# Normalising x on VectorE tile by tile, and rotating one tile of the first queries ahead, in an attention and feed-forward layer on eight cores

**Profile.** The page is one execution under the profiler, slowest core; times in us unless marked ns, Lnnn a source line. Parts: engine busy times, 40 slices in busy tenths (PEclk is TensorE's granted clock), DMA queues, the critical chain, the costliest instruction groups (busy, mean ns, idle before and its releaser), DMA issues.

```text
span 172.1 us, 2795 instructions; the slowest of 8 cores (166.6 to 172.1 us)
## 1 busy us (share of the span) xinstructions
PE 150.4 (87%) x1026; PEld 96.6 (56%) x1030; DVE 98.4 (57%) x181; ACT 89.5 (52%) x163; POOL 61.4 (36%) x68
## 2 busy tenths in 40 slices
PE   4949996999867699997895999989889998999984
PEld 3835654565533557474474564456346766767662
DVE  0454249804998923766842638888864844483420
ACT  2071504025669631519777459985867543455510
POOL 3220030009999950199920099992000130000000
PEclk9996999579999999999999999999999999999999
DMA  4899999600289060000000000000000000000001
GB/s 120 197 289 307 235 306 296 177 14 0 40 204 298 11 244 4 0 2 0 0 4 0 0 4 0 0 0 0 0 0 4 0 0 6 0 2 4 0 27 34
DMA packets 11197, 12.17 MB, mean 71 GB/s; under 512 B 3760, under 2 KB 9648, under 8 KB 11056
## 3 DMA queue, kind: packets, MB, share of 16 engines
q1 hardware_dynamic: 11184, 12.00, 24.7%
HBM read 11.21 MB, written 0.26 MB: 67 GB/s over the span
## 4 chain that ended last, share of the span: by engine, by line
PE 64%; ACT 10%; POOL 8%; issue 7%; DVE 6%; DMA 3%; SPq 0%; POOLq 0%; DVEq 0%; ACTq 0%
PE psum L886 56%; PE psum L1081 6%; DMA x_sb<-in_x 3%; POOL small L430 2%; ACT p_sb L589 2%; POOL q_swap L312 1%; POOL q_swap L311 1%; POOL q L314 1%; POOL q L313 1%; ACT gelu_win L601 1%; DVE small L772 1%; ACT x_sb L524 1%; ACT w_t L558 1%; ACT pt L329 1%; ACT x_sb L531 1%
## 5 line engine op out<-in xcount | busy, mean ns | idle before, releaser
L886 PE MATMUL psum<-keys,q 128*128 128x512 f32 (+3 forms) x96 | 38.7, 518 | 0.9 <-POOL q L314 0.5
L763 DVE TENSOR_REDUCE small<-psum 128x1 f32<-128x512 f32 (+7 forms) x32 | 23.1, 751 | 25.6 <-PE psum L886 25.4
L589 ACT ACTIVATE p_sb<-psum,small 128x512 f32<-128x512 f32 (+7 forms) x32 | 23.5, 741 | 2.4 <-DVE small L763 2.4
L329 ACT ACTIVATE pt<-psum 128x512 f32<-128x512 f32 x24 | 13.9, 594 | 20.7 <-PE psum L1081 15.4
L772 DVE TENSOR_REDUCE small<-gelu_win 128x1 f32<-128x1024 f32 x16 | 19.0, 1216 | 9.0 <-ACT gelu_win L601 9.0
L1081 PE MATMUL psum<-identf,p_sb 128*128 128x128 f32 x144 | 19.5, 276 | 3.5 <-ACT p_sb L589 3.5
L886 PEld LDWEIGHTS psum<-keys,q 128*128 128x128 f32 x96 | 15.1, 193 | 11.0 <-issue 8.5
L601 ACT ACTIVATE gelu_win<-psum,small 128x1024 f32<-128x1024 f32 x16 | 18.6, 1201 | 4.9 <-PE psum L886 4.4
L1081 PEld LDWEIGHTS psum<-identf,p_sb 128*128 128x128 f32 x144 | 15.9, 141 | 8.7 <-ACT p_sb L589 6.2
L886 PE MATMUL psum<-pt,kv_tok 128*64 128x128 f32 x288 | 17.8, 275 | 0.0
L311 POOL TENSOR_TENSOR q_swap<-q,sinq_sb 32x640 f32<-32x640 f32 (+1 forms) x6 | 7.9, 1322 | 25.5 <-ACT q L547 25.1
(11 more groups left out here) (108 smaller groups left out, 224.4 us busy)
## 6 DMA issues: line engine op xcount, KB each, us to landing
w_raw<-in_w SPq DMA_DIRECT2D x2, 1024.0 KB, 9.3
wo_sb<-in_w_o SPq DMA_DIRECT2D x1, 2048.0 KB, 11.6
x_sb<-in_x SPq DMA_DIRECT2D x3, 512.0 KB, 7.6
wqn<-in_wqn_t SPq DMA_DIRECT2D x4, 384.0 KB, 6.1
wq<-in_wqr SPq DMA_DIRECT2D x4, 192.0 KB, 7.4
x_sb<-in_x SPq DMA_DIRECT2D x2, 256.0 KB, 3.9
cos_sb<-in_cos_k SPq DMA_DIRECT2D x2, 256.0 KB, 6.6
sin_sb<-in_sin_k SPq DMA_DIRECT2D x2, 256.0 KB, 7.0
```

Of the source, the lines that this page charges most:

```text
L329: eng.activation(dst, src, ACT.Copy).then_inc(S[f"pt_in{k}"], 1)
L589: ins = act.activation(p_sb[m % 2][:, c0:c0 + w], s[:, c0:c0 + w], ACT.Exp, bias=sm["mcol"][:, nb:nb + 1], accum_out=sums_of(n)[:, at:at + 1])
L763: ins = dve.tensor_reduce(sm["mcol"][:, nb:nb + 1], slot[n % 2][:, c0:c0 + w], AX.X, ALU.max, negate=True)
L886: return pe.matmul(dst, lhs, rhs, start=start, stop=stop, skip_group_check=True)
```

**Timings so far.**

| | before |
|---|---|
| median of 3 runs | 174.5 us (173.25 to 174.55) |
| profiled execution, its own time | 173.88 us |
| its span, slowest core (core 2) | 172.1 us, granted clock 0.970 |
| spans of the other cores | 166.6 to 169.7 us, granted clock 0.980 to 1.000 |
| TensorE busy | 150.4 us (87%) |
| VectorE, ScalarE, GpSimd busy | 98.4, 89.5, 61.4 us |
| chain that ended last | TensorE 64%, ScalarE 10%, GpSimd 8%, VectorE 6%, DMA 3% |

**Task.**

```python
xn = layernorm(x)
kv_c = xn @ W_kv_down                       # 256 -> 64
q_c = xn @ W_q_down                         # 256 -> 192
k_nope, k_rope, v = kv_c @ W_k_nope, kv_c @ W_k_rope, kv_c @ W_v
q_nope, q_rope = q_c @ W_q_nope, q_c @ W_q_rope
q = concat(q_nope, rope(q_rope)); k = concat(k_nope, rope(k_rope))
attn = softmax(causal(q @ k.T / sqrt(192))) @ v @ W_o
def quant_linear(x, w, b):                  # int8: one scale for x, one per row of w
    qx, sx = quant(x); qw, sw = quant(w)
    return (qx @ qw.T) * (sx * sw) + b
ffn = quant_linear(gelu(quant_linear(xn, w1, b1)), w2, b2)
out = x + attn + ffn
```

**Modification.** VectorE normalises both parts of the first batch, and counts up after each tile; TensorE turns a tile as soon as it is normalised. Of the two banks of turned x ScalarE copies one and VectorE the other. Part 1 of x is loaded from ScalarE's queue, and the load of wd no longer waits for the first x. The host lays out x, x_own, wd, W_o and the tables so that each partition reads one contiguous piece, and cosines and sines come in one load. The 48 products on constants at the start become 40. VectorE rotates the first queries in three portions, tile 3 ahead, then tiles 4 to 7, then 0 to 2; fill(0) moves ahead of fold 1 and kv, and the second group's queries and fold 2 go to other banks.

```diff
-FIRST_BANKS = (5, 7, 7, 5, 6, 4, 7, 5, 6)
+FIRST_BANKS = (5, 7, 7, 5, 6, 4, 6, 4, 7)
...
             for c, done in ((slice(0, 2), S["x_first"]), (slice(2, PT), x_parts[0])):
-                sp.dma_start(x_sb[:, c, :], x_tok[:, c, :]).then_inc(done, 16)
-            load_x(1)
-            sp.wait_ge(S["x_first"], 16)
-            sp.dma_start(wd[:, :, :], wd_in.rearrange("(k p) n -> p k n", p=P)).then_inc(S["wd_in"], 16)
+                sp.dma_start(x_sb[:, c, :], x[:, c, :]).then_inc(done, 16)
+            sp.dma_start(wd[:, :, :], wd_in).then_inc(S["wd_in"], 16)
             sp.dma_start(wk_sb[:, :, :], wk_t).then_inc(S["wk_in"], 16)
             load_wqn(0)
...
+            act.dma_start(x_sb[:, PT:2 * PT, :], x[:, PT:2 * PT, :]).then_inc(x_parts[1], 16)
+
             def turned_x(t):
-                for k in range(2):
-                    act.wait_ge(S["xt_psum"], 2 * t + k + 1)
-                    act.activation(xt[:, k, t * CH:(t + 1) * CH], bank[2 * t + k], ACT.Copy).then_inc(S["xt_done"], 1)
+                act.wait_ge(S["xt_psum"], t + 1)
+                act.activation(xt[:, 0, t * CH:(t + 1) * CH], bank[2 * t], ACT.Copy).then_inc(S["xt_done"], 1)
...
-            layernorm(0)
             turned_x(0)
             down(0)
             turned_x(1)
...
-            def shift():
-                dve.wait_ge(S["rstd_done"], 1)
-                dve.scalar_tensor_tensor(out=sm["shift"][:, 0:PT], in0=mv[:, 0:PT, 0], scalar=-1.0, in1=sm["rstd"][:, 0:PT],
-                                         op0=ALU.mult, op1=ALU.mult).then_inc(S["shift_done"], 1)
-
             def layernorm(t):
                 dve.wait_ge(S["rstd_done"], t + 1)
                 for k in range(PT * t, PT * t + PT):
-                    ins = dve.tensor_scalar(x_sb[:, k, :], x_sb[:, k, :], mv[:, k, 0:1], sm["rstd"][:, k:k + 1],
-                                            ALU.subtract, ALU.mult)
-                ins.then_inc(S["xn_done"], 1)
+                    dve.tensor_scalar(x_sb[:, k, :], x_sb[:, k, :], mv[:, k, 0:1], sm["rstd"][:, k:k + 1],
+                                      ALU.subtract, ALU.mult).then_inc(S["xn_done"], 1)
+
+            def turned_x(t):
+                dve.wait_ge(S["xt_psum"], t + 1)
+                dve.tensor_copy(xt[:, 1, t * CH:(t + 1) * CH], bank[2 * t + 1]).then_inc(S["xt_dve"], 1)
...
             statistics(0)
-            shift()
+            layernorm(0)
+            turned_x(0)
             statistics(1)
+            down_copies(0)
             layernorm(1)
-            down_copies(0)
+            turned_x(1)
             down_copies(1)
...
-            def rotate_parts(odd):
-
+                dst = kt_b[:, c] if k else kt_a[h][:, :]
+                dve.tensor_tensor(dst, bank[2 * h + k], tab[:, h, k, :], ALU.mult).then_inc(S["kr_prod"], 1)
+
+            def rotate_parts(odd, tiles):
+
+                ts, nt = slice(tiles.start, tiles.stop), len(tiles)
                 i = JOB_AT["query", (0, odd)]
-                src = job_bank(i).rearrange("p (h i t) -> p h i t", h=2, t=OT)
-                dst, swap = (t[:, :, odd::2, :].rearrange("p i h t -> p h i t") for t in (q[0], q_swap))
+                src = job_bank(i).rearrange("p (h i t) -> p h i t", h=2, t=OT)[:, :, ts]
+                dst, swap = (t[:, ts, odd::2, :].rearrange("p i h t -> p h i t") for t in (q[0], q_swap))
                 upper, lower, rows = slice(0, ROPE // 2), slice(ROPE // 2, ROPE), slice(0, ROPE)
 
                 def table(tab, rows):
                     n = rows.stop - rows.start
-                    return tab[rows, :].rearrange("p (i t) -> p i t", t=OT).unsqueeze(1).broadcast_to([n, 2, NT, OT])
+                    return tab[rows, :].rearrange("p (i t) -> p i t", t=OT)[:, ts].unsqueeze(1).broadcast_to([n, 2, nt, OT])
 
                 dve.wait_ge(S["job_full"], i + 1)
                 dve.tensor_tensor(swap[upper], src[lower], table(sinq_sb, lower), ALU.mult)
                 dve.tensor_tensor(swap[lower], src[upper], table(sinq_sb, upper), ALU.mult).then_inc(S["q0_parts"], 1)
-                dve.tensor_tensor(dst[rows], src[rows], table(cosq_sb, rows), ALU.mult).then_inc(used(i), 1)
+                ins = dve.tensor_tensor(dst[rows], src[rows], table(cosq_sb, rows), ALU.mult)
+                if tiles.start == 0:
+                    ins.then_inc(used(i), 1)
+                    wait_used(dve, i)
+                else:
+                    ins.then_inc(S["q0_parts"], 1)
...
+            def rotate_first(tiles, parts):
+                for odd in range(2):
+                    rotate_parts(odd, tiles)
+                dve.wait_ge(S["q0_parts"], parts)
+                rotate_sum(tiles)
+
             first_keys(0)
-            dve.wait_ge(S["tabq_in"], 32)
-            for odd in range(2):
-                rotate_parts(odd)
-            for odd in range(2):
-                wait_used(dve, JOB_AT["query", (0, odd)])
-            dve.wait_ge(S["q0_parts"], 2)
-            rotate_sum(range(FIRST_TILE, FIRST_TILE + 1))
+            dve.wait_ge(S["tabq_in"], 16)
+            rotate_first(range(FIRST_TILE, FIRST_TILE + 1), 4)
             first_keys(1)
-            rotate_sum(range(FIRST_TILE + 1, NT))
+            rotate_first(range(FIRST_TILE + 1, NT), 8)
             maxima(0)
-            rotate_sum(range(FIRST_TILE))
+            rotate_first(range(FIRST_TILE), 10)
...
             def turn_x(t):
-                pe.wait_ge(S["xn_done" if t else "xn_act"], 1)
-                for k in range(2):
-                    for i in range(PT):
+                for i in range(PT):
+                    pe.wait_ge(S["xn_done"], PT * t + i + 1)
+                    for k in range(2):
                         ins = pe.transpose(bank[2 * t + k][:, i * P:(i + 1) * P], x_sb[:, PT * t + i, k * P:(k + 1) * P], identf[:, :])
-                    ins.then_inc(S["xt_psum"], 1)
+                ins.then_inc(S["xt_psum"], 1)
 
             def down(t):
 
                 pe.wait_ge(S["wd_in"], 16)
-                pe.wait_ge(S["xt_done"], 2 * t + 2)
+                pe.wait_ge(S["xt_done"], t + 1)
+                pe.wait_ge(S["xt_dve"], t + 1)
...
-                    wait_used(pe, JOB_AT["kv", 0])
+                    wait_used(pe, JOB_AT["query", (1, 1)])
...
-                    wait_used(pe, JOB_AT["fold", 2])
+                    wait_used(pe, JOB_AT["query", (1, 0)])
...
-            for _ in range(48):
+            for _ in range(40):
...
             first_keys(1)
+            fill(0)
             for kind, k in (("fold", 1), ("kv", 0)):
                 job(kind, k, JOB_AT[kind, k])
-            fill(0)
             for kind, k in (("query", (1, 0)), ("query", (1, 1)), ("fold", 2)):
...
-            "x": np.concatenate([x[b][tokens], x[1 - b]]), "x_own": x[b][own], **shared,
-            "cos_k": cos_k, "sin_k": sin_k, "cos_q": cos_q, "sin_q": sin_q, "mask": mask}.items()})
+            "x": np.concatenate([x[b][tokens], x[1 - b]]).reshape(TT, P, D).transpose(1, 0, 2),
+            "x_own": x[b][own].reshape(2, P, D).transpose(1, 0, 2), **shared,
+            "tab_k": np.stack([cos_k, sin_k], axis=1).reshape(P, 2, 2, CH).transpose(0, 2, 1, 3),
+            "tab_q": np.stack([cos_q, sin_q], axis=1), "mask": mask}.items()})
```

More of the change, by code:

```diff
@@ L175, in jobs, with build @@
     return [(kind, k, JOB_AT[kind, k]) for p, kind, k in JOBS.get(n, ()) if p == pos]
-def build(nc, x, x_own, wd_in, wkr_in, wk_t, wv_t, wqn_t, wqr, w_o, w1, b1, w2, b2, cos_k, sin_k, cos_q, sin_q, mask, out):
+def build(nc, x, x_own, wd_in, wkr_in, wk_t, wv_t, wqn_t, wqr, w_o, w1, b1, w2, b2, tab_k, tab_q, mask, out):
     with ExitStack() as ctx:
@@ L197, in build @@
         acc = sb("acc", [P, 2, D], F32)
-        cosq_sb = sb("cosq_sb", [P, OWN], F32)
-        sinq_sb = sb("sinq_sb", [P, OWN], F32)
+        tabq = sb("tabq", [P, 2, OWN], F32)
+        cosq_sb, sinq_sb = tabq[:, 0, :], tabq[:, 1, :]
         wv_sb = sb("wv_sb", [P, HKV, LAT], F32)
@@ L234, in build @@
         kt_b = sb("kt_b", [P, 2 * CH], F32, prep)
-        cos_sb = sb("cos_sb", [P, T], F32, prep)
-        sin_sb = sb("sin_sb", [P, T], F32, prep)
+        tab = sb("tab", [P, 2, 2, CH], F32, prep)
         x_sb = sb("x_sb", [P, TT, D], F32, prep)
@@ L271, in build @@
             consts ones_set pool_half mask_set sums_ready var_done rstd_done shift_done xn_done xn_act
-            xt_psum xt_done down_psum down_act down_dve kr_psum kr_prod kr_even kr_odd kr_late lat_copied dve_step pool_step
+            xt_psum xt_done xt_dve down_psum down_act down_dve kr_psum kr_prod kr_even kr_odd kr_late lat_copied dve_step pool_step
             q0_lat q0_parts q0_done q_rotated ring_full ring_read max_done pt_full0 pt_full1 pt_in0 pt_in1 pv_done norm_done recip_done
@@ L338, in _ @@
         def _(sp):
-            x_tok = x.rearrange("(t p) d -> p t d", p=P)
             def load_x(t):
                 c = slice(t * PT, (t + 1) * PT)
```

(51 more changed lines are left out.)

**Predicted.** TensorE was taken as busy 87% of the span but waiting for a serial start in the first 50 us. Gains of 1.5 (rotation), 0.5 (x) and about 0.3 (half clock) sum to 2.3 us: 172.2 us, range 169.6 to 175.0.

**Outcome.** The kernel now needs 4.3% more time.

| | before | after |
|---|---|---|
| median | 173.88 us (171.21 to 174.55, 4 runs) | 179.97 us (179.53 to 180.09, 4 runs) |
| ratio to before | | 1.043 (95% interval 1.038 to 1.048) |
| span of the slowest core in the profile | 172.1 us | 177.8 us |
| granted clock of that core | 0.970 | 0.962 |
| TensorE busy on it | 150.4 us | 151.5 us |

A forecast was written before the change was run, and what follows sets the result against it.

The forecast's parts named there:

- the arrival of x: Start of the kernel: the first x, for which VectorE waited 1.23 us, comes some 0.5 us earlier.
- The larger pieces of x: Loads of the first x: larger pieces per partition should give some 0.5 us.
- strongest way to the other side: After the first down projection: TensorE idles, clock falls on every core, VectorE late, 176 us; slower by over 1%: 0.12.
- the gap that the prediction had named: TensorE idle between the first down projection and the second half's tiles, so the clock falls on every core.
- The front: Up to the second down projection: starts near 16.3 us on core 0, as before; the first nearly 2 us earlier.
- The rotation: First queries in portions: second queries and GpSimd's long rotation some 1.7 us earlier, some given back, 1.5 us counted.
- the real gain: Behind the second down projection: earlier first scores and earlier long rotation on GpSimd, counted as 1.5 us.
- rotating one tile: First queries on VectorE, before the first scores: one tile first costs about 1 us instead of 4.3.
- a reordering that takes no work off TensorE: First scores no longer stand behind fold and transposes; second queries end some 1.7 us earlier.
- the half clock of the first scores: First scores on TensorE: two products took 2.02 us at half clock, against about 1.1 us later.

**Why the prediction was wrong.**

The prediction was 172.2 us, a little over 1% below the 174.5 us that it started from; the kernel took 179.97 us, 4.3% slower. The step that failed first is the arrival of x: the prediction gave it a gain of 0.5 us, and it came about 3 us later.

- **Main cause, missed: the load of part 1 of x on ScalarE's queue delays part 0.** With part 1 back on SyncE's queue behind part 0, and nothing else undone, the changed kernel took 173.81 us (ratio to before 1.011 instead of 1.043), and the loads of part 0 landed 3.3 to 4.0 us after their issue on the eight cores instead of 5.4 to 6.8 us. The other way round, that one load moved to ScalarE's queue in the kernel before made it slower by 2.0% (176.43 us). The prediction counted a gain of 0.5 us for the arrival of x from larger pieces and passed over the second queue. On one queue part 0 went ahead. On two, part 1, which in the kernel before is first read at about 9 us, took more than half of the early traffic on the slowest core: by 6 us ScalarE's queue had moved 0.48 MB and SyncE's, which carries part 0, 0.30 MB. The DMA engines were nearly full then (a busy share of 0.94 from 2 to 8 us), and every engine waits for part 0. The Trainium skill has the sharing of the engines in its page "DMA: Bandwidth & Descriptors", section "Issuing engines are not separate DMA queues": transfers started by the scalar, sync or gpsimd engine run on the same 16 DMA engines and interleave. The landings above agree. No run loaded part 1 from ScalarE's queue at a later time, so how much lies in the second queue and how much in the 1 us earlier issue is open.
- **The larger pieces of x gave nothing.** With x laid out as before and the rest of the change kept, the time was 180.20 us, and the second pair of tiles was read at 7.3 to 9.5 us, against 7.6 to 9.0 us with the new layout. The wait of wd for the first x did not matter either: with it restored beside the queue of part 1 the time was 173.52 us against 173.81 us.
- **The half clock added to the loss, behind two gaps, of which the prediction had one.** It named a falling clock as its strongest way to the other side, at 176 us, put it behind the first down projection, and gave slower only 12 in 100. The first gap comes from the late x: on the slowest core the products on constants end at 8.0 us, the first turned tile comes at 12.1 us, the granted clock is 0.50 from about 12 to 18 us, and the down projection's four products take 3.72 us instead of 1.96 us. The second is the gap that the prediction had named: behind 1.6 us of idle time the clock is 0.50 again from about 22 to 28 us, and the next eight products take 5.36 us instead of 2.80 us. On two other cores only the second fall came (first down projection 1.96 us, second 5.01 and 4.70 us). The one core that kept its clock had a span of 171.3 us, the slowest 177.8 us. The slowest core of the kernel before had lost 4.4 us to its clock too, so that of the 5.7 us between the slowest cores about 3.6 us are late work and about 2 us a larger loss of clock. With 72 products on constants instead of 40, x being as late, the time was 176.97 us, 3.0 us less; on four of eight cores the clock then fell behind the second gap.
- **The front was nearly as forecast, at an equal arrival of x.** The prediction had the second down projection start near 16.3 us, as before, since VectorE now does in a row what three engines shared. From the reading of the second pair of tiles to the second down projection it took 10.85 us before (5.40 to 16.25 us). With part 1 back on SyncE's queue it took 11.46 us (5.41 to 16.87 us) on the core that kept its clock throughout, and 11.77 us (4.90 to 16.67 us) on another. So the new order is 0.6 to 0.9 us longer, where the prediction had counted zero.
- **The rotation gained 0 us, not 1.5 us.** This was to be the real gain. Alone in the kernel before it gave 172.87 us, a ratio of 1.002 (0.996 to 1.009). The first scores do start 2.9 us sooner behind the second down projection, but fold and transposes, which had filled the wait for the rotation, now stand behind the scores, and a new wait of 1.31 us for the copy of kv to leave its bank comes in. From the second down projection to the second scores, with which GpSimd's long rotation starts, it is 18.33 us against 17.71 us at full clock. The mis-sized terms: rotating one tile took seven operations of 0.21 to 0.28 us, from 33.48 to 35.20 us on the slowest core, 1.7 us and not 1; and 1.7 us were credited to a reordering that takes no work off TensorE. Part of what the prediction hoped to win was the half clock of the first scores (2.02 us against 1.07 us). That was indeed gone, but on five of eight cores it came back in the second group's queries, where four products took up to 2.07 us instead of about 1.1 us.

What is left open: with part 1 back on its queue the changed kernel is still about 1% above the kernel before. The 0.6 to 0.9 us of VectorE's order and the clock that still fell behind the first down projection on three of eight cores, the three longest, would account for most of it; that is argued, as no run undid VectorE's order alone.

**What to carry to other kernels.**

Here a second queue gave the first transfer of the kernel no rate, only competition. Where the DMA engines are nearly full, put on one queue, in the order of need, what all wait for, and let a later transfer start behind it. When the head of a kernel is moved by 2 or 3 us, look at what TensorE does meanwhile: on the slowest core here the half clock cost more (over 5 us) than the late work itself (3.6 us). Work that keeps TensorE busy until the data is there must be sized to the new arrival, and a second gap behind it can cost the clock again. Compare a clock loss with what the kernel before already lost. A reordering on a busy engine gains only the idle time that it removes: sum the waits before and after (here 1.85 us against 1.12 and 1.31 us) before counting the operation that now comes sooner.

**What the runs showed that was not expected.**

- One load of 512 KB on a second queue raised the landing of two loads of 256 KB from 3.3 to 4.0 us (with the load behind them on their own queue) to 5.4 to 6.8 us, and gained nothing clear itself: it landed 5.2 to 7.5 us after its issue, against 5.3 to 7.5 us.
- Pieces of 2 KB instead of 1 KB per partition did not bring part 0 sooner: the second pair of tiles was read at about the same time, the first pair at 5.0 to 6.7 us against 4.6 to 5.6 us. The count of packets of the whole kernel fell from 11,197 to 7,181 with the new layouts.
- The clock is a matter of each core: in one and the same execution core 0 was granted 1.00 from 12 to 20 us and core 1 0.59, with second pairs of tiles read only 0.74 us apart (8.22 and 8.96 us). TensorE's gap before the first turned tile was 1.91 us on the one and 4.12 us on the other. Most of that difference is not the arrival of x: the same 40 products on constants took 7.30 us on core 0 and 5.83 us on core 1, so that they ended at 9.47 and 7.99 us.
